# Sums over edges of a message layer: nodes by features against features by nodes

## The edit

Messages and one-hots change places. The messages are stationary, in two halves of 128 features; the one-hots move, 512 and then 128 columns. The sums come out features by nodes, in the layout that `hT` has, so that the transposes and one of the two copies are gone. A tile has eight matmuls, a group 32. The opening and closing matmuls with zeros take the same shapes.

```diff
-         ("f2T", 2, "act"), ("o1", 4, "act"),
+         ("o1", 4, "act"),
...
-        agg1 = bT[:, 0:NC * NF].rearrange("p (m n) -> p m n", n=NF)
+        SUM1 = [(f, at, to) for f in range(2) for at, to in ((0, D), (D, NP))]
...
             act.wait_ge(s_agg, 2)
-            act.activation(agg1, ps[:, 0:NC * 512].rearrange("p (m n) -> p m n", n=512)[:, :, 0:NF], ACT.Copy).then_inc(s_agg1, 1)
-            take_turned("f2T", hT, 2)
+            act.activation(hT[:, 0:2, :], ps[:, 0:2048].rearrange("p (f n) -> p f n", n=1024)[:, :, 0:NP], ACT.Copy).then_inc(s_agg1, 1)
...
-            open_sums(NF)
+            for f, at, to in SUM1:
+                pe.matmul(ps[:, 1024 * f + at:1024 * f + to], zeros[:, 0:P], iota[:, 0:to - at], start=True, stop=False)
             with pe.Fori(0, NB4 // 3) as i:
                 for k in range(3):
...
                     for j in range(4):
-                        for m in range(NC):
-                            for part in (featH, featL):
-                                last = pe.matmul(ps[:, 512 * m:512 * m + NF], hotL[k][:, j, m * P:(m + 1) * P], part[:, 4 * k + j, :],
+                        for part in (featH, featL):
+                            for f, at, to in SUM1:
+                                last = pe.matmul(ps[:, 1024 * f + at:1024 * f + to], part[:, 4 * k + j, f * P:(f + 1) * P], hotL[k][:, j, at:to],
                                                  start=False, stop=False)
                     last.then_inc(s_slot_used[k], 1)
-            close_sums(NF).then_inc(s_agg, 1)
+            for f, at, to in SUM1:
+                last = pe.matmul(ps[:, 1024 * f + at:1024 * f + to], zeros[:, 0:P], iota[:, 0:to - at], start=False, stop=True)
+            last.then_inc(s_agg, 1)
 
             pe.wait_ge(s_agg1, 1)
-            turn_nodes("f2T", agg1, 2)
-            taken("f2T", 1)
             product("o1", 0, NP, [(w_o1s, hT[0:64, 0, :])])
```

More of the change, by code:

```diff
@@ L866, in _ @@
             act.activation(etab[:, :, 0:20], raw20, ACT.Copy).then_inc(s_table, 1)
[L868 to L876, removed]
             def take_early(part):
@@ L1918, in _ @@
             last.then_inc(s_maxT, 1)
[L1920 to L1928, removed]
             def mark_sums(opens):
```

## The program it belongs to

```python
x = x + layer0(relu(layernorm(x)), ...)
h = relu(layernorm(x))
# second layer: 128 channels, F = 32 features; s, v are gathered rows of the projected h (one per edge)
Wf   = ((ssp(f_ij @ W1 + b1) @ W2 + b2) * rcut)          # filter weights of an edge
edge = concat([s*ys*Wf0, sum_c(v*yv)*Wf1, s*yv*Wf2, v*ys*Wf3], -1)   # 8*32 = 256 numbers an edge that are used
agg  = segment_sum(edge, idx_i, 625)                     # the sums over edges
os1, ov1 = agg[scalars] @ w_f2o1_s / 8, agg[vectors] @ w_f2o1_v / 8
x = x + concat([ssp(os1) @ w_f2o2_s, ov1 @ w_f2o2_v]) / sqrt(128)
# third layer (dense, 3 rounds) and fourth layer (2 rounds) follow
```

## Baseline

| what | value |
|---|---|
| time, median of 3 runs | 1428.4 us (1419.81 to 1429.46) |
| profiled execution: its own time | 1418.75 us |
| profiled execution: span | 1417.0 us |
| TensorE matmul (PE) busy | 1166.1 us, 82% |
| TensorE weight load (PEld) busy | 819.0 us, 58% |
| VectorE (DVE) busy | 867.3 us, 61% |
| ScalarE (ACT) busy | 435.7 us, 31% |
| chain that ended last, by engine | PE 58%, DVE 17%, DMA 10%, issue 6%, ACT 5% |
| granted TensorE clock, mean | 0.916 |

### One profiled run, no edit

One profiled execution on the slowest core, in us unless ns is written; L12 is line 12 of the kernel. 1 busy time (PEld: TensorE's weight loads), 2 busy tenths in 40 slices (PEclk: granted clock), 3 DMA queues, 4 the chain that ended last, 5 costly groups with the idle time before them and its releaser, 6 DMA issues.

```text
span 1417.0 us, 15192 instructions
## 1 busy us (share of the span) xinstructions
PE 1166.1 (82%) x5432; PEld 819.0 (58%) x5433; DVE 867.3 (61%) x1392; ACT 435.7 (31%) x617; POOL 443.9 (31%) x408
## 2 busy tenths in 40 slices
PE   4597687058797689999897998899799695989996
PEld 3464343033353367644456987577688584778885
DVE  7628236971564738877568996727977788541211
ACT  2316022011211722200237995543123123332321
POOL 5777577781576211110027770000000000010000
PEclk9799899579899889999979999999899898989898
DMA  6217799762865014442124112034545555210000
GB/s 214 44 13 237 274 382 372 237 216 106 274 180 158 1 60 134 163 135 75 47 41 143 49 41 89 4 130 162 200 163 188 165 199 201 76 60 31 0 0 37
DMA packets 74832, 187.83 MB, mean 133 GB/s; under 512 B 14918, under 2 KB 17963, under 8 KB 69524
## 3 DMA queue, kind: packets, MB, share of 16 engines
q1 hardware_dynamic: 45540, 100.35, 20.8%
q0 software_dynamic: 21600, 64.66, 15.6%
q10 hardware_dynamic: 7632, 22.02, 4.2%
HBM read 149.93 MB, written 36.97 MB: 132 GB/s over the span
## 4 chain that ended last, share of the span: by engine, by line
PE 58%; DVE 17%; DMA 10%; issue 6%; ACT 5%; POOL 2%; SPq 2%; DVEq 0%; ACTq 0%; PEldq 0%
PE ps L2138 24%; DMA work<-in_L_gnn_basis 5%; PE ps L2043 5%; PE ps L2101 4%; PE ps L2033 4%; PE ps L1954 4%; PE ps L1810 3%; DVE aux L1675 3%; PE ps L1868 2%; DVE work L1352 2%; PE ps L2013 2%; POOL aux L758 2%; PE ps L1841 2%; PE ps L2086 1%; DMA xs<-in_x 1%
## 5 line engine op out<-in xcount | busy, mean ns | idle before, releaser
L2138 PE MATMUL ps<-work_r,hT_r 128*128 128x512 f32 x600 | 199.1, 414 | 20.1 <-DVE att_r L1647 19.3
L2138 PEld LDWEIGHTS ps<-work_r,hT_r 128*128 128x128 f32 x600 | 116.8, 198 | 51.8 <-issue 23.1
L2138 PE MATMUL ps<-work_r,att_r 128*128 128x512 f32 x300 | 122.6, 409 | 0.0
L1651 DVE TENSOR_TENSOR bT_r<-bT,fT_r 128x512 fp32r<-128x512 f32 x50 | 38.7, 776 | 132.7 <-ACT fT_r L1080 132.4
L736 POOL DMA_INDIRECT etab_d<-aux,edge x80 | 95.2, 1190 | 49.6 <-issue 48.2
L1675 DVE SCALAR_TENSOR_TENSOR aux<-aux,attb 128x1024 f32<-128x1024 f32 x84 | 102.9, 1280 | 0.5 <-DMA aux<-in_L_gnn_basis 0.5
L1810 PE MATMUL ps<-wA 128*128 128x512 f32 x192 | 87.6, 616 | 14.5 <-DMA wA<-in_L_gnn_W_bwd 6.1
L749 POOL DMA_INDIRECT lg<-pair_d,reli x84 | 85.9, 1023 | 29.0 <-issue 25.3
L1954 PE MATMUL ps<-work,hT_r 128*128 128x512 f32 x168 | 86.0, 647 | 10.4 <-DVE work L1426 7.3
L1352 DVE SCALAR_TENSOR_TENSOR work<-work,attb 128x1024 f32<-128x1024 f32 x58 | 72.0, 1301 | 30.2 <-DMA work<-in_L_gnn_basis 30.2
L2138 PE MATMUL ps<-fT_r,wA_r 128*128 128x512 f32 x250 | 85.1, 412 | 4.7 <-DVE bT_r L1651 4.7
(11 more groups left out here) (387 smaller groups left out, 2640.9 us busy)
## 6 DMA issues: line engine op xcount, KB each, us to landing
aux<-in_L_gnn_basis SPq DMA_DIRECT2D x44, 512.0 KB, 3.9
work<-in_L_gnn_basis SPq DMA_DIRECT2D x30, 512.0 KB, 7.6
fT<-in_L_gnn_basis POOLq DMA_DIRECT2D x24, 512.0 KB, 4.4
wA<-in_L_gnn_basis SPq DMA_DIRECT2D x22, 512.0 KB, 3.9
work<-early_d POOLq DMA_DIRECT2D x9, 1024.0 KB, 6.4
wA<-in_L_gnn_W_self ACTq DMA_DIRECT2D x7, 1024.0 KB, 13.3
pair_d<-aux SPq DMA_DIRECT2D x5, 1280.0 KB, 12.0
early_d<-work ACTq DMA_DIRECT2D x5, 1024.0 KB, 16.3
```

The costliest lines, as they stand in the source:

```text
L2138: last = pe.matmul(o, lhsT, rhs, start=start and n == 0, stop=stop and n == 2)
```

## On the chip

About level: a run takes 0.48% more time than it did.

| | before | after |
|---|---|---|
| median time, 38 runs each | 1422.6 us (1414.7 to 1432.2) | 1430.0 us (1423.6 to 1436.9) |
| ratio after to before, 95% interval | | 1.0048 (1.0035 to 1.0061) |
| span of the profiled execution | 1417.0 us | 1430.7 us |
| loop of sums, first matmul to first closing matmul | 758.86 to 870.38: 111.5 us | 765.98 to 887.52: 121.5 us |
| from there to the first `o2` matmul | 887.33 - 870.38 = 16.95 us | 902.58 - 887.52 = 15.06 us |

The kernel is slower by half a per cent, 0.0048 x 1422.6 = 6.8 us (5.0 to 8.7 by the interval). The two spans differ by more, 13.7 us, but 7.1 us of that had come together before the loop begins, in work that the change doesn't touch, and the two profiled executions don't stand alike among their kernels' runs: that of before took 1418.75 us, 3.8 under the median, that of after 1432.44 us, 2.4 over it.

A forecast was written before the change was run, and what follows sets the result against it. The prediction took TensorE, in place of VectorE, to limit the loop of sums: about +7 us there and about 2.1 us saved behind it made +5 us, 1433 us, range 1421 to 1470.

The forecast's parts named there:

- Main cause: Loop of sums: a 128-column matmul costs 110 ns, a pair 345 ns, a group of 16 pairs 5.5 us.
- the floor is the load of weights: Short matmuls on TensorE: a floor of 110 ns, seen at 2 columns, laid to each matmul's own weight load.
- with TensorE in place of VectorE as its limit: Loop of sums: TensorE sets the pace, 118 us with the slow first group, growth about 7 us.
- Behind the loop: Closing matmuls to end of copies into hT: 3.4 us before, one copy of some 1.3 us stays, about 2.1 saved.
- The sum: Whole kernel: loop growth of about 7 us less about 2.1 us saved behind it, +5 us, 1433 us.
- float32r columns under 256 go at the pace of plain float32 ones: Loop of sums, rival: 217 ns for 128 columns, group 7.2 us, about 1469 us; slower by over 1% had chance 0.22.
- the short matmuls hide their loads: Loop of sums, rival: VectorE sets the pace, time about 1424 us; no chance of its own given.

## Looking back

### Why the prediction was right, and which terms were off

**Main cause, priced rightly.** The change makes the kernel 0.48% slower because half of the matmuls in the loop of sums move only 128 columns, and such a matmul costs about 110 ns, as much as one of 2 columns. The prediction put a pair of 512 and 128 columns at 235 + 110 = 345 ns, from undisturbed matmuls of 512 and of 2 columns in the fourth layer; the trace after has four matmuls every 0.69 us, 345 ns a pair, and 5.52 us a group where 5.5 was forecast and 4.9 was the pace before. The long matmuls go by their columns (256 took 122 ns, 512 took 235), so the excess lies with the short one. With the columns cut as 320 and 320, and all else of the change kept, a pair took 0.29 us, the loop of sums was 110.8 us in place of 121.5, and the kernel took 1420.7 us, a ratio to the kernel before of 0.9986 (0.9954 to 1.0018). So the cut at 512 carries the loss.

**That the floor is the load of weights** was argued in the prediction. The runs show the floor: with 448 and 192 columns a pair took 0.31 us, less than with 512 and 128, so 192 columns fit under it, and columns don't go slower in a short matmul. That the load sets it fits, since every matmul has a load of its own in the trace (as many weight loads as matmuls), but no run changed the load alone. The Trainium skill, "TensorE: Matmul & The Clock Gate", section "LDWEIGHTS (loading the stationary operand)", gives a load as its columns divided by 1.2, in ns; worked out for 128 columns, that is an estimate of 107 ns. The trace agrees at a granted clock of 1.00: matmuls of 2 columns came 110 ns apart. At a granted clock of 0.50 they came 213 ns apart, which that formula, having no clock in it, doesn't give.

Two places in the trace of the kernel before bear on it further. An earlier layer has the same pair of shapes in bf16, 512 and then 128 columns, each with a 128x128 load of its own:

```profile
690.07 0.38 PE L2013 MATMUL ps<-work 128*128 128x512 bf16 x1
690.28 0.22 PE L2014 MATMUL ps<-work 128*128 128x128 bf16 x1
...
691.97 0.38 PE L2013 MATMUL ps<-work 128*128 128x512 bf16 x1
```

Seven such pairs take 1.90 us, 271 ns a pair where float32r takes 345, at the same granted clock of 1.00. The line of the bf16 loads, and below it one of the float32r loads in the kernel after (shortest, median and longest in ns), show that the records of the two loads differ as well:

```profile
L2014 PEld LDWEIGHTS ps<-work x168: 95/98/100, 516.1 to 692.0; 128*128 128x128 bf16 x168
L2081 PEld LDWEIGHTS ps<-work_r x224: 186/189/333, 766.0 to 880.9; 128*128 128x128 f32 x112
```

The other place is the run of 2-column matmuls in the fourth layer where the granted clock stood at 0.50 (1.2 GHz); three of them, two in the row shown and one in the row left out, take 0.64 us there:

```profile
1240.09 0.56 PE L2138 MATMUL ps<-gws_r,hT_r 128*128 128x2 f32 x2
...
1240.73 0.56 PE L2138 MATMUL ps<-gws_r,hT_r 128*128 128x2 f32 x2
```

So the floor is no fixed time that every matmul or every load costs: it goes with the type and with the clock. That is what a load of float32r weights as the limit asks for, but another cost of this type that goes with the clock isn't ruled out.

**The loop grew by 10.0 us, not 7.** The step that failed is "with TensorE in place of VectorE as its limit", in both halves. The prediction read the loop of before as VectorE's pace and gave the new one no waits: 118 us. TensorE alone needs that (13.48 us for the first 64 matmuls and 19 x 5.52 for the rest are 118.4; with VectorE's wait moved behind the products that don't write the slot, TensorE never stopped and the loop took 118.6). But a slot, one of three buffers for a group's messages and one-hots, comes free only when TensorE has used it. VectorE makes the lower part of a group, without which TensorE can't start on it, behind the messages of the next one, and those waited for the slot that TensorE had still to leave. So for 94 us of the loop before, and for 63 us of the loop after, one TensorE group and one VectorE group stood one behind the other on the chain, and two groups got done in such a round: 10.5 us before, 11.5 after. The same later wait in the kernel before cut its loop from 111.5 to 107.7 us (in one run), which VectorE's own pace as the limit would not have allowed. Here the loop followed the sum of one TensorE group and one VectorE group for every two groups, not the slower engine: the change paid for its longer matmuls and kept 2.9 us of waits (121.5 - 118.6) that the prediction had put at nothing.

**Behind the loop 1.9 us were saved, not 2.1.** On TensorE the forecast held: the degree product, the last one on TensorE before VectorE goes on, started 880.04 - 870.38 = 9.7 us behind the loop before, and 895.08 - 887.52 = 7.6 us after. But the work that waits there needs VectorE's degrees too, and in the chain after it is VectorE's scaling by them (line 1609) that ends last, at 901.06 us; TensorE's product ended 0.3 us earlier, at 895.08 + 5.64 = 900.7 us. The rest of the gain went into that.

**The sum.** Forecast was +7 - 2.1, about +5 us; the traces give +10.0 - 1.9 = +8.1 us, the runs +6.8 us (5.0 to 8.7). That the forecast of 1433 us lies only 3 us from the measured 1430.0 is in part luck: it was counted from 1428.4 us, a median of three runs that lay 5.8 us above that of 38, and this made up for more than the growth that was missing. Of the two rivals, that float32r columns under 256 go at the pace of plain float32 ones asked for 7.2 us a group, and that the short matmuls hide their loads (1424 us) for about 4.7 (16 pairs of 235 + 60 ns); both fell with the 5.52 us.

### What to carry to other kernels

When operands change places, count matmuls by their columns. Here float32r matmuls of 2, 128 and 192 columns all came to about 110 ns, and one of 256 to 122, so a short one paid for columns that it didn't move. A remainder was cheaper spread over equal pieces (640 as 320 and 320: 0.29 us a pair) than left as a short one (512 and 128: 0.345 us). In bf16 the pair of 512 and 128 took 0.271 us, so the price has to be read for the type at hand. And before naming the engine that limits a loop with turning slots, follow the chain through one round: here a wait placed ahead of work that doesn't need the slot coupled two engines that could overlap.

### What the runs showed of the hardware that was not expected

VectorE's one-hots of 128x640 took 550 ns in the kernel after by the median, but up to 751 ns; before, none took over 550 ns. In the first half of the loop after, a VectorE group on the chain took 5.64 us (790.98 to 796.62) where it had taken 5.33 before. With 320 and 320 columns none took over 552 ns, with 448 and 192 some took up to 756; with VectorE's later wait none took over 553 in the changed kernel, but one took 708 in the kernel before. So it comes neither with the 512 moving columns as such nor with the exchange of operands alone; it may hang on how the engines fall together in time. What collides there was not tried.
